# Edge stage of a graph network: single TensorE steps in alternation, two message products taken over to the next turn

### What does this kernel compute?

```python
h = jnp.concatenate([n_embed[senders], n_embed[receivers]], axis=-1)   # 512
h = jnp.tanh(h @ W0 + b0)        # 416
h = jnp.tanh(h @ W1 + b1)        # 324
h = h @ W2 + b2                  # 256
h = h * (e_embed @ Wg)           # gate from 128 edge features
return _segment_mean(h, senders, n_embed.shape[0])
```

### What was edited?

The lists of steps of TensorE, ScalarE and VectorE are in another order. Message steps 2 and 3 of a group (`lag` gives -2) run one turn later than steps 0 and 1, so these three engines run one turn more at the end. The `bH` bank of a layer-2 part now depends on the group's parity too, and a part waits for the low part two before it, across groups. GpSimd's and SyncE's lists are as before.

```diff
+            def lag(c):
+                return -1 if c < GC // 2 else -2
 def first(t, m):
-                    wait(pe, s_lo2, H2T * j + m - 1 if m == 2 else H2T * j)
+                    wait(pe, s_lo2, H2T * j + m - 1)
-    ... bH[m % 2] ...
+    ... bH[(z + m) % 2] ...        # also in second_tanh and second_low
 def second(t, c):
-                    j, z = t.group(-1), t.slot(-1)
+                    back = lag(c)
+                    j, z = t.group(back), t.slot(back)
 # TensorE
                 def body(t):
                     transposes(t, 0)
+                    places_before(t)
+                    second(t, 2)
                     transposes(t, 1)
                     first(t, 0)
-                    places_before(t)
+                    second(t, 3)
                     transposes(t, 2)
                     first(t, 1)
+                    second(t, 0)
                     transposes(t, 3)
-                    second(t, 0)
                     second(t, 1)
                     first(t, 2)
-                    second(t, 2)
-                    second(t, 3)
                     places_after(t)
-                edge_loop(pe, body, -1, 3, G - 1, G + 1)
+                edge_loop(pe, body, -1, 3, G - 1, G + 2)
 # ScalarE: gate_out(t, c) takes t.group(lag(c))
                 def body(t):
                     first_tanh(t, 0)
+                    gate_out(t, 2)
                     first_tanh(t, 1)
+                    gate_out(t, 3)
                     second_tanh(t, 0)
                     first_tanh(t, 2)
                     second_tanh(t, 1)
+                    gate_out(t, 0)
                     first_tanh(t, 3)
-                    gate_out(t, 0)
                     gate_out(t, 1)
                     second_tanh(t, 2)
-                    gate_out(t, 2)
-                    gate_out(t, 3)
 # VectorE: message(t, c) takes t.group(lag(c))
                 def body(t):
-                    one_hots(t)
                     first_low(t, 0)
+                    message(t, 2)
+                    places(t)
                     first_low(t, 1)
                     add(t, 0)
+                    message(t, 3)
                     second_low(t, 0)
-                    places(t)
+                    one_hots(t)
                     first_low(t, 2)
                     add(t, 1)
                     second_low(t, 1)
+                    message(t, 0)
+                    add(t, 2)
                     first_low(t, 3)
-                    add(t, 2)
-                    message(t, 0)
                     message(t, 1)
                     add(t, 3)
                     second_low(t, 2)
-                    message(t, 2)
-                    message(t, 3)
# stage after the edge stage: VectorE's table words, and ScalarE's step ends
-                        max_val=64 * BK, skip_runtime_bounds_check_because="...")
+                        max_val=64 * BK)
-                        min_val=1, max_val=NST, skip_runtime_bounds_check_because="...")
+                        min_val=1, max_val=NST)
```

More of the change, by code:

```diff
@@ L689, in first @@
                         pe.wait_ge(s_lo1, (j + 1) * GC)
-                    wait(pe, s_lo2, H2T * j + m - 1 if m == 2 else H2T * j)
+                    wait(pe, s_lo2, H2T * j + m - 1)
                     cols = slice(m * H2P, (m + 1) * H2P)
                     for k in range(H1F):
-                        split_product(bH[m % 2][0:H2P, :], (w1h[:, k, cols], w1l[:, k, cols]),
+                        split_product(bH[(z + m) % 2][0:H2P, :], (w1h[:, k, cols], w1l[:, k, cols]),
                                       (hidden1h[:, z, k], hidden1l[:, z, k]), k == 0, False)
-                    pe.matmul(bH[m % 2][0:H2P, :], w1h[0:H1Q, H1F, cols].bitcast(F32R),
+                    pe.matmul(bH[(z + m) % 2][0:H2P, :], w1h[0:H1Q, H1F, cols].bitcast(F32R),
                               hidden1h[0:H1Q, z, H1F].bitcast(F32R), start=False, stop=True).then_inc(s_L1, 1)
                 def second(t, c):
-                    j, z = t.group(-1), t.slot(-1)
-                    if not t.has(-1):
+                    back = lag(c)
+                    j, z = t.group(back), t.slot(back)
+                    if not t.has(back):
                         return
@@ L705, in second @@
                         pe.wait_ge(s_lo2, H2T * (j + 1))
-                        pe.wait_ge(s_eT[z], 16 * (t.use(-1) + 1))
+                        pe.wait_ge(s_eT[z], 16 * (t.use(back) + 1))
                     wait(pe, s_msg, j * GC + c - 1)
@@ L784, in second_tanh @@
                     act.wait_ge(s_L1, H2T * j + m + 1)
-                    src = bH[m % 2][0:rows, :]
+                    src = bH[(z + m) % 2][0:rows, :]
                     act.activation(hidden2h[0:rows, z, m].bitcast(F32R), src, ACT.Tanh,
@@ L791, in gate_out @@
                 def gate_out(t, c):
-                    j = t.group(-1)
-                    if not t.has(-1):
+                    j = t.group(lag(c))
+                    if not t.has(lag(c)):
                         return
@@ L805, in body @@
                     second_tanh(t, 1)
+                    gate_out(t, 0)
                     first_tanh(t, 3)
-                    gate_out(t, 0)
                     gate_out(t, 1)
                     second_tanh(t, 2)
-                    gate_out(t, 2)
-                    gate_out(t, 3)
-                edge_loop(act, body, -1, 3, G - 1, G + 1)
+                edge_loop(act, body, -1, 3, G - 1, G + 2)
             @blk.vector
@@ L866, in second_low @@
                         wait(v, s_L2, (j - 1) * GC)
-                    v.tensor_tensor(hidden2l[0:rows_m, z, m].bitcast(F32R), bH[m % 2][0:rows_m, :],
+                    v.tensor_tensor(hidden2l[0:rows_m, z, m].bitcast(F32R), bH[(z + m) % 2][0:rows_m, :],
                                     hidden2h[0:rows_m, z, m], ALU.subtract).then_inc(s_lo2, 1)
@@ L900, in message @@
                 def message(t, c):
-                    j, z = t.group(-1), t.slot(-1)
-                    if not t.has(-1):
+                    j, z = t.group(lag(c)), t.slot(lag(c))
+                    if not t.has(lag(c)):
                         return
@@ L933, in _ @@
                 v.wait_ge(s_one, 3)
-                edge_loop(v, body, -2, 3, G - 5, G + 1)
+                edge_loop(v, body, -2, 3, G - 5, G + 2)
                 v.wait_ge(s_next, G)
@@ L1096, in body @@
                         turn_words[0:1, bass.ds(it * (LOADS // 4), LOADS // 4)], engines=[v.engine], min_val=0,
-                        max_val=64 * BK, skip_runtime_bounds_check_because="turns before a step and up to three more")
+                        max_val=64 * BK)
                     for u in range(LOADS):
@@ L1259, in body @@
                         ends[0:1, bass.ds(a, 1), 0:B].rearrange("p a b -> p (a b)"), engines=[act.engine],
-                        min_val=1, max_val=NST, skip_runtime_bounds_check_because="the table is built between 1 and NST")
+                        min_val=1, max_val=NST)
                     for b in range(B):
```

### Where does the old version spend its time?

How to read it: one execution, slowest core, us unless ns; L and a number is a source line. 1 busy time by engine, 2 the same in 40 slices (tenths; PEclk the granted TensorE clock), 3 DMA queues, 4 the chain that set the end, 5 groups by cost and what they waited for, 6 DMA issues and landing times. The chain is left out here.

```text
span 3707.1 us, 68629 instructions
## 1 busy us (share of the span) xinstructions
PE 3298.7 (89%) x19277; PEld 2783.2 (75%) x19278; DVE 2156.1 (58%) x5404; ACT 1576.1 (43%) x3210; POOL 1363.5 (37%) x1410
## 2 busy tenths in 40 slices
PE   7688888888888888888888889899999999999999
PEld 6466766777767666767676766777888999999888
DVE  7566666666666665666666668899444211124422
ACT  2344545554555444555454547777111111111244
POOL 2556666666666555666665422222000000000000
PEclk9799999999999999999999989999999999999999
DMA  4444444444444433444444368888755666666465
GB/s 159 138 124 129 129 129 130 136 132 126 134 133 134 124 119 118 129 132 132 135 125 120 97 190 254 253 263 264 228 176 176 205 210 211 205 218 203 144 206 163
DMA packets 288343, 605.46 MB, mean 163 GB/s; under 512 B 38577, under 2 KB 195850, under 8 KB 288266
## 3 DMA queue, kind: packets, MB, share of 16 engines
q1 hardware_dynamic: 170848, 321.14, 28.0%
q0 software_dynamic: 73216, 232.67, 20.7%
q10 hardware_dynamic: 44202, 50.63, 4.0%
HBM read 493.97 MB, written 110.32 MB: 163 GB/s over the span
## 5 line engine op out<-in xcount | busy, mean ns | idle before, releaser
L998 PE MATMUL bank<-ring,parts 128*128 128x320 f32 x4000 | 641.6, 316 | 5.4 <-issue 2.5
L998 PEld LDWEIGHTS bank<-ring,parts 128*128 128x128 f32 x4000 | 595.1, 188 | 16.3 <-issue 10.9
L679 PE MATMUL bank<-w2h,hidden2h 108*128 108x256 f32 x1248 | 421.0, 337 | 143.1 <-DVE rows_out L906 112.0
L624 POOL DMA_INDIRECT msgs<-rows_out,sidx x416 | 427.5, 1028 | 306.9 <-PE bank L712 157.4
L617 POOL DMA_INDIRECT p_in<-p_tab,gidx x416 | 402.1, 967 | 289.2 <-issue 125.6
L617 POOL DMA_INDIRECT q_in<-q_tab,gidx x416 | 408.7, 982 | 231.3 <-issue 116.1
L679 PE MATMUL bank<-hidden1h,w1h 128*108 128x512 f32 x936 | 422.1, 451 | 23.7 <-DVE hidden2l L867 22.0
L679 PEld LDWEIGHTS bank<-w2h,hidden2h 108*128 108x128 f32 x1248 | 248.6, 199 | 194.0 <-DVE rows_out L906 142.4
L680 PE MATMUL bank<-hidden1l,w1h 128*108 128x512 f32 x936 | 382.6, 409 | 0.1
L681 PE MATMUL bank<-hidden1h,w1l 128*108 128x512 f32 x936 | 380.0, 406 | 0.0
L681 PE MATMUL bank<-w2h,hidden2l 108*128 108x256 f32 x1248 | 366.1, 293 | 4.2 <-issue 4.1
(11 more groups left out here) (243 smaller groups left out, 6137.6 us busy)
## 6 DMA issues: line engine op xcount, KB each, us to landing
ring<-counts SPq DMA_DIRECT2D x250, 800.0 KB, 4.3
R_buf<-msgs SPq DMA_DIRECT2D x544, 130.0 KB, 3.0
counts<-cells ACTq DMA_DIRECT2D x125, 320.0 KB, 3.4
eT<-in_edge_T SPq DMA_DIRECT2D x104, 256.0 KB
p_in<-p_tab,gidx POOLq DMA_INDIRECT x416
q_in<-q_tab,gidx POOLq DMA_INDIRECT x416
msgs<-rows_out,sidx POOLq DMA_INDIRECT x416
p_tab<-p_out SPq DMA_DIRECT2D x25, 208.0 KB, 1.9
```

What stands on the lines that cost most here:

```text
L624: pool.indirect_dma_start(out=msgs[:], in_=rows_out[:, z, c], in_offset=None, out_offset=bass.IndirectOffsetOnAxis(ap=sidx[:, z, c:c + 1], ...
L679: pe.matmul(out, lh.bitcast(F32R), rh.bitcast(F32R), start=first, stop=False)
L998: mm = pe.matmul(banks[q][:, 0:NW], part[:, TB * i + a, h * P:(h + 1) * P].bitcast(dt), ring[:, slot, a].bitcast(dt), start=first and x == ...
```

### How fast was the old version?

| | us |
|---|---|
| time, median of 3 runs | 3271.97 (3269.51 to 3274.46) |
| span of the profiled execution | 3707.1 (its own time outside the profiler was not recorded) |
| busy of that span: TensorE (PE) | 3298.7 (89%) |
| VectorE (DVE) | 2156.1 (58%) |
| ScalarE (ACT) | 1576.1 (43%) |
| GpSimd (POOL) | 1363.5 (37%) |

### What did the forecast say?

It took TensorE as the edge stage's fullest engine, its waits removable down to near GpSimd's floor. 104 turns x 1.7 us = 177 us less, cut to about 130 us, gave 3,140 us, range 3,050 to 3,240 us.

### Faster or slower?

New time over old: 1.0228, so slower.

| | before | after |
|---|---|---|
| time, median | 3272.86 us (3269.51 to 3274.46) | 3346.86 us (3340.39 to 3353.17) |
| ratio, 95% interval | | 1.0228 (1.0213 to 1.0244) |
| span of the profiled execution | 3707.1 us | 3351.3 us |
| busy TensorE, VectorE, ScalarE, GpSimd | 3298.7, 2156.1, 1576.1, 1363.5 us | 3187.5, 2117.2, 1587.5, 1346.3 us |

The changed kernel is 74.0 us slower, and yet its profiled span is 356 us shorter. The profile of before was taken in an execution that was far slower than the timed ones: 3707 us against 3272 us.

A forecast was written before the change was run, and what follows sets the result against it.

The forecast's parts named there:

- the extra turn: End of the edge stage: one more turn, which with the later stage's bounds checks may cost some 10 us.
- The gain of 177 us, cut to 130 us: Edge stage: 1.7 us less a turn, 104 x 1.7 us = 177 us, cut to about 130 us for the longer profiled span.
- the waits that the new order was to remove: TensorE, edge stage, 300 us: most of 21.3 us before message steps' first products, a few of 14.4 us before transposes.
- GpSimd's floor: Edge stage: 12 gathers and scatters, 0.99 us each and 0.30 us between, 15.5 us a turn; new turn about 17.1 us.
- The prediction's way to a slower time: Edge stage: VectorE's earlier place step waits for the scatter's landing, 0.5 us a turn passed on: 3,325 us; slower 0.11.
- TensorE as what bounds the stage: Edge stage, about 2,000 us: TensorE is its fullest engine, busy 258.18 of 300 us, with waits of 2.6 us a turn.

The follow-up runs named there:

- the kernel before with clamps: Kernel before, edge stage untouched, table loads of the later stage unchecked, a one-operation clamp on what ScalarE and VectorE wait for: 3271.74 us, ratio 1.0001.

### Why was the prediction wrong?

It said 3,140 us, faster. The kernel took 3346.86 us against 3272.86 us, 74.0 us slower.

**Main cause: the run-time bounds checks in the stage behind the edge stage.** With the two checks alone added to the kernel before, it took 3331.50 us, 59.8 us more; with the check on VectorE's words alone 3316.91 us, 45.2 us more. At 16 of the 17 loads of 8 words, one for each 32 steps, VectorE then stands 1.8 to 4.1 us while its own instruction stream works through the load and the checks, 0.275 us a word. Its idle time there is 47.9 us with the checks and 13.3 us without. TensorE takes its matrices from VectorE one step at a time there: it was idle 33.6 us more in this stage, and its products took 18.4 us more, as its granted clock fell from 0.99 to 0.95 in the mean. The prediction named these checks and put them, with the extra turn, at "some 10 us" because no row had a price. This term was mis-sized, about sixfold. The diff itself showed that 17 loads of 8 words on the engine that feeds TensorE get them, and 25 loads of 5 words on the engine that clears the banks.

**The gain of 177 us, cut to 130 us: the step that failed.** It took TensorE's idle time in the edge stage, 41.8 us in 300 us, from a profile of a 3707 us execution as idle time of a 3272 us kernel, and took off a quarter for the difference. In an execution as long as the timed ones the kernel before has TensorE busy for 300.00 of the same 300 us: the waits that the new order was to remove aren't there. The last message step started at 2159 us in the execution of 3707 us and at 1722 us in the one of 3270 us, and everything after it took the same time to within 2 us. So a stretch of the 3707 us profile could stand for the timed kernel in the later stages, and not in the edge stage. In the trace pair the new order seems to save 420 us there, and none of it is in the timed runs.

**GpSimd's floor: right, and not used to its end.** The prediction worked out 15.5 us a turn from 12 issues of 0.99 us with 0.30 us between, and a new turn of 17.1 us near it. In an execution as long as the timed ones the issues of the kernel before take 15.29 us a turn, back to back. The 3707 us profile could have shown this too: 104 turns of 15.5 us are 1,612 us, and of 3272 us there are left for GpSimd, less the 1,548 us that followed the last message step and less the 109 us before its first gather, 1,615 us. The timed kernel had no room above the floor, so the gain that the sum wanted was not there.

**The order alone costs 17.3 us, and the way named for it was not the main one.** With a register operation that bounds what is waited for, in place of the checks, the new order took 3289.04 us, and the kernel before 3271.74 us. The prediction's way to a slower time was VectorE's place step waiting for the scatter to land, 0.5 us a turn. The wait came, 54.6 us in 300 us, but with the step put back it fell to 23.8 us and the time only to 3285.15 us. What the order changes is when in VectorE's two-input sum an issue of GpSimd begins: between 300 and 1500 us, 110 issues took over 1.02 us in place of 61, each begun while a sum was running. The mean issue went from 0.969 to 0.984 us, and 12 x 0.0157 us x 104 turns = 19.6 us. With the sum replaced by an operation of about the same length that reads one tensor, no issue took over 1.02 us, a turn went from 15.47 to 15.21 us and the kernel from 3289.04 to 3261.39 us. Why the new order puts the two engines in this phase was not traced.

**TensorE as what bounds the stage: half right.** It is full too, at 15.2 us a turn (its busy time reads 1200.00 of 1200 us at turns of 15.29 us and of 15.21 us alike, so the reading alone doesn't say that it sets the turn), but with about a tenth of its work of the stage left out the kernel did not get faster: 3308.49 us, as issues of GpSimd stretched to 1.011 us, and 3255.20 us once the sum read one tensor, with TensorE idle for 7% of the edge stage's steady part and the turn still 15.19 us.

### What carries over to other kernels?

Where the profiled span is outside the scatter of the timed runs, find the stage in which they differ before any idle time of it is spent: counts times durations of the engine with the fewest gaps, here 12 issues of GpSimd x 104 turns, say what the timed run can have been. Read a diff for its small edits: here the dropped reason that skips a run-time check put a register operation and an assert for each word at the head of a loop, 17 x 2.2 us = 37 us on the engine that feeds the busiest one, and that check alone cost 45.2 us. Look at the gap in front of every instruction and not only at busy shares: here an engine at 76% busy, with 0.305 us between any two of its instructions, was full.

### What did the runs show of the hardware?

- GpSimd's issue of an indirect DMA took 0.942 to 1.007 us in all 795 issues of the kernel before with clamps that didn't begin in one of VectorE's sums (300 to 1500 us), with 0.305 us in the mean to the next one. The sum reads both of its inputs outside the banks; issues that began while it ran took up to 1.326 us there and up to 1.420 us in the new order.
- How long an issue took went with its start relative to the sum's. In the new order, issues that began 0.05 to 0.15 us into a 128x384 sum took 1.29 us in the mean (11 of them); those whose start was within 0.045 us of the sum's, 0.948 us (35 of them). No issue that had begun before the sum took over 1.02 us, and those sums were not longer either (0.553 us in the mean, 0.555 us for all). With the sum replaced by an operation with one input no issue took over 1.02 us (947 of 947). By what way the sum makes an issue longer, no trace shows.
- Taking work off TensorE, which was busy 1200.00 of 1200 us, made the kernel 36.8 us slower (3308.49 us). More of GpSimd's issues then began inside VectorE's sums: 300 against 147 in 1200 us, and 139 issues over 1.02 us against 61. With one input in place of the sum's two the same kernel took 3255.20 us.
- A bounds check on 8 loaded words added 16 instructions to VectorE's stream, 2.2 us in all. With the load of the words, which took 0.60 to 1.44 us by itself (17 loads, median 0.87 us), VectorE stood 1.8 to 4.1 us there in the kernel with the checks alone, at 16 of the 17 loads.
- In the stage of 544 steps TensorE's granted clock was lower where it idled more: 0.95 in the mean with the checks, 13% of which stage it stood idle, against 0.99 and 8% without them; the mean of its 1,088 products of 128x320 went from 0.382 to 0.397 us. Idle time alone doesn't fix it: from 300 to 1500 us, with less work for TensorE, it stayed at 1.00 with 7% idle and one input in place of the sum's two, and was 0.97 with 8% idle and the two-input sum. Why was not measured.
- One execution of the kernel before took 435 us more than its timed ones, all but 15 us of it in the edge stage, with releases, mostly on ScalarE, that the profile could not place and a mean granted clock of 0.94 up to the last message step, where the kernel with clamps had 1.00. Its cause stays open.
